# Constant multiplications on TensorE in the pauses of the first and the last tile of a two-layer recurrent block

**Profile.** One profiled execution on the slowest core, in us unless ns is written; L12 is line 12 of the kernel. 1 busy time (PEld: TensorE's weight loads), 2 busy tenths in 40 slices (PEclk: granted clock), 3 DMA queues, 4 the chain that ended last, 5 costly groups with the idle time before them and its releaser, 6 DMA issues. The chain is left out here.

```text
span 1034.4 us, 13864 instructions
## 1 busy us (share of the span) xinstructions
PE 947.9 (92%) x5232; PEld 656.7 (63%) x5232; DVE 672.2 (65%) x1143; ACT 306.5 (30%) x470; POOL 300.3 (29%) x196
## 2 busy tenths in 40 slices
PE   3986899999999999999999999999999999989567
PEld 2674478755867578755867578755867578646534
DVE  3326873789448873789478974788458874778340
ACT  2043123441044313431144314331144314232101
POOL 0423321343015431343015431343015431341000
PEclk9697699999999999999999999999999999989768
DMA  9200000000000001300011110000000000000000
GB/s 353 99 0 1 0 2 1 0 1 1 0 0 0 0 1 60 138 2 2 1 41 42 41 43 1 1 1 21 0 0 0 0 22 1 1 0 22 1 1 20
DMA packets 4768, 23.74 MB, mean 23 GB/s; under 512 B 560, under 2 KB 1200, under 8 KB 2544
## 3 DMA queue, kind: packets, MB, share of 16 engines
q1 hardware_dynamic: 4720, 23.08, 5.9%
HBM read 20.98 MB, written 2.10 MB: 22 GB/s over the span
## 5 line engine op out<-in xcount | busy, mean ns | idle before, releaser
L251 POOL TENSOR_TENSOR MX<-MX,XA 128x1024 f32<-128x1024 f32 x40 | 86.8, 2178 | 280.5 <-DVE MX L933 179.0
L283 POOL TENSOR_TENSOR PR<-RB,KB 128x512 f32<-128x512 f32 x80 | 98.6, 1243 | 138.3 <-PE EX L622 57.9
L622 PE MATMUL EX<-PR,CONST 128*128 128x512 f32 x160 | 87.6, 649 | 14.1 <-DVE QB L978 6.8
L978 DVE TENSOR_TENSOR QB<-EX,VB 128x512 f32<-128x512 f32 x112 | 77.0, 688 | 34.7 <-PE EX L622 31.8
L1058 DVE TENSOR_TENSOR ST<-EX,CONST 128x512 f32<-128x512 f32 x64 | 41.9, 687 | 53.8 <-PE EX L632 53.5
L277 POOL TENSOR_TENSOR PR<-RB,KB 128x512 f32<-128x512 f32 x16 | 37.8, 2380 | 126.6 <-DVE SQ L886 90.8
L987 DVE TENSOR_REDUCE RD<-QB 128x64 f32<-128x512 f32 (+2 forms) x104 | 71.4, 686 | 3.6
L310 POOL TENSOR_TENSOR X<-X,MX 128x1024 f32 (+1 forms) x8 | 18.9, 2361 | 175.9 <-DVE MX L1001 175.9
L505 PE MATMUL PT<-MX,Wk 128*128 128x256 f32 x256 | 65.5, 403 | 0.0
L505 PE MATMUL PO<-MX,Wfk 128*128 128x256 f32 x256 | 60.6, 392 | 4.2 <-DVE MX L900 4.2
L514 PE MATMUL PO<-Wo,XM 128*128 128x512 f32 x128 | 59.5, 619 | 4.0 <-DVE XM L1102 4.0
(11 more groups left out here) (132 smaller groups left out, 1800.2 us busy)
## 6 DMA issues: line engine op xcount, KB each, us to landing
Wk<-squares SPq DMA_DIRECT2D x2, 1024.0 KB, 7.3
Wv<-squares SPq DMA_DIRECT2D x2, 1024.0 KB, 8.8
Wr<-squares SPq DMA_DIRECT2D x2, 1024.0 KB, 8.1
Wg<-squares SPq DMA_DIRECT2D x2, 1024.0 KB, 9.0
Wo<-squares SPq DMA_DIRECT2D x2, 1024.0 KB, 11.4
Wfk<-squares SPq DMA_DIRECT2D x2, 1024.0 KB, 12.3
Wfr<-squares SPq DMA_DIRECT2D x2, 1024.0 KB, 13.3
Wfv<-squares SPq DMA_DIRECT2D x2, 1024.0 KB, 14.2
```

The lines of the kernel that those rows point to most:

```text
L251: nc.gpsimd.tensor_tensor(mx[:, :, :, :], mx[:, :, :, :], XA[:, :, :, 1:T + 1], ALU.add).then_inc(s["mixed"], 1)
L283: nc.gpsimd.tensor_tensor(o[:, :].rearrange("p (k t s) -> p k t s", t=h, s=h), r.unsqueeze(3).broadcast_to(shape), k.unsqueeze(2).broadcas ...
L622: last = nc.tensor.matmul(EX[c % 2][:, :], HEAD, PR[BUFFER[c]][:, :], start=True, stop=True)
L978: nc.vector.tensor_tensor(out[:, :].rearrange("p (k t s) -> p k t s", t=h, s=h), EX[c % 2][:, :].rearrange("p (k t s) -> p k t s", t=h, s= ...
```

**Old kernel.**

| | before |
|---|---|
| time, median of 3 runs | 1026.38 us (1025.95 to 1028.07) |
| the profiled execution: its time, its span | 1036.21 us, 1034.4 us |
| mean granted TensorE clock over the span | 0.952 |
| PE busy | 947.9 us (92%) |
| DVE, ACT, POOL busy | 672.2, 306.5, 300.3 us |
| PE busy of 100 us, in 150 to 250 us | 98.35 us, clock 1.00 |
| PE busy of 10 us, clock, in 40 to 50 us | 9.46 us, 0.66 |
| the same in 90 to 100 us | 7.12 us, 0.66 |
| the same in 110 to 120 us | 10.00 us, 0.50 |
| the same in 980 to 990 us | 6.72 us, 0.52 |
| the same in 1000 to 1010 us | 5.84 us, 0.50 |
| PE idle before the second half of `mix_r_g` in the first tile | 1.75 us |
| PE idle before `turn_a(1)` | 4.12 us |
| PE idle in 130 to 134 us | 2.03 us, clock then 0.72 (132 to 134 us) |

**Computes.**

```python
xa = ln(x)                                     # layer norm 1
sx = shift(xa) - xa
t = tanh((xa + sx * maa_x) @ maa_w1)           # low-rank mixing, 5 outputs
xw, xk, xv, xr, xg = (xa + sx * (maa_j + t_j @ maa_w2_j) ...)
w = exp(-exp(time_decay + tanh(xw @ dec_w1) @ dec_w2))
r, k, v, g = xr @ Wr, xk @ Wk, xv @ Wv, silu(xg @ Wg)
def step(s, r, k, v, w):                       # scanned over time, 32 heads of 16
    a = k[:, None] * v[None, :]
    return w[:, None] * s + a, r @ (u * a + s)
y = groupnorm(out) * g
x1 = x + y @ Wo
xc = ln(x1)                                    # layer norm 2
x = x1 + sigmoid(xr2 @ Wfr) * (square(relu(xk2 @ Wfk)) @ Wfv)
```

**Modification.** A helper multiplies `IDENT` (as weights) with the 256 columns of `CONST` (`IDENT` and `HEAD`) a given number of times into half of bank PT or PO (256 of its 512 columns), which nothing reads before it is written anew. The calls wait for no semaphore and set none. In `tile` they stand in the branch that only the last tile takes (29 matmuls); the other calls are in the straight code of the first tile (28 matmuls). `sum_pairs(0, 0, 5)` is cut in two around one of them.

```diff
+            def keep_busy(bank, count):
+                for _ in range(count):
+                    nc.tensor.matmul(bank, IDENT, CONST[:, 0:2 * P], start=True, stop=True)
...
                     project(m, ln, F_V, "Wv", PT, "v_ready", HALVES[1])
+                else:
+                    keep_busy(PT[:, 0:2 * P], 12)
                 pe.wait_ge(s["gnormed"], n + 1)
...
                     project(m, ln, F_R, "Wr", PM, "r_ready", HALVES[0])
+                else:
+                    keep_busy(PT[:, 0:2 * P], 5)
                 pe.wait_ge(s["gated"], n + 1)
...
                     pe.wait_ge(s["mix_scaled"], (m + 1) * 2 * NF)
+                else:
+                    keep_busy(PT[:, 0:2 * P], 6)
                 turn_c(n)
...
                     sum_pairs(m, 0, 2)
+                else:
+                    keep_busy(PT[:, 0:2 * P], 6)
                 pe.wait_ge(s["fk_in"], n + 1)
...
             pe.wait_ge(s["const_loaded"], 32)
+            keep_busy(PO[:, 0:2 * P], 4)
             turn_a(0)
+            keep_busy(PO[:, 0:2 * P], 6)
             hidden(0, 0)
...
             mix_r_g(0, 0)
+            keep_busy(PO[:, 0:2 * P], 2)
             mix_r_g(0, 1)
...
             pe.wait_ge(s["r_copied"], 1)
+            keep_busy(PO[:, 0:2 * P], 6)
             turn_a(1)
             pe.wait_ge(s["state_done"], 1)
-            sum_pairs(0, 0, 5)
+            sum_pairs(0, 0, 4)
+            keep_busy(PO[:, 0:2 * P], 10)
+            sum_pairs(0, 4, 5)
             turn_v(0)
```

**After the run.** New time over old: 0.9897, so faster.

| | before | after |
|---|---|---|
| time, median of 5 runs each | 1026.38 us (1024.24 to 1028.54) | 1015.14 us (1014.32 to 1018.73) |
| ratio, with its 95% interval | | 0.9897 (0.9872 to 0.9922) |
| the profiled execution: time, span | 1036.21 us, 1034.4 us | 1017.07 us, 1015.3 us |
| mean granted TensorE clock | 0.952 | 0.978 |
| PE busy | 947.9 us | 955.2 us |

The change takes 11.2 us off the median. TensorE does more work than before and the span is shorter.

A forecast was written before the change was run, and what follows sets the result against it. TensorE was taken as the bound mid-kernel, with its waits and clock falls costing time in the first and last tile; of 16.4 us in all, about two thirds, 11 us, gave 1015.5 us, range 1009 to 1022.5 us.

The forecast's parts named there:

- The last tile: 7.3 us less: In the last tile, Wfk saves 2.9 us, Wo 2.6 and each group of eight transposes 0.9: 7.3 us.
- With the pauses filled down to idle times of 1.1 to 2.1 us, the clock stays up: Last tile: 12, 5, 6 and 6 constant matmuls leave idle 2.1, 1.1, 1.4 and 1.5 us, so no clock fall.
- The first tile: up to 9.1 us from the three filled pauses: First tile: up to 3.1 us around Wk, 2.7 behind turn_a(1)'s pause, up to 3.3 behind the 6.35 us pause.
- Two thirds of the sum of 16.4 us, 11 us: First and last tile give 16.4 us together; 11 taken, for VectorE and GpSimd pacing and possible clock falls in remaining gaps.
- Nothing was put down for the start: Start of the first tile, up to the hidden matmuls: the prediction listed no saving there.
- The other side: constant matmuls at 1.2 GHz overrun the pauses: Pauses of 3.28 and 6.35 us: fillers at 0.88 us each overrun, adding about 3.5 us, near 1030; slower: chance 0.06.

**Why the prediction was right in its total and not in all of its steps.**

The main cause of the 11.2 us (1026.38 to 1015.14 us, ratio 0.9897) is TensorE's clock. With its pauses in the first and the last tile filled, TensorE runs the work behind them at 2.4 GHz instead of 1.2 GHz. With the same 57 instructions at the same places, but 16 columns instead of 256 each, the kernel took 1026.42 us, a ratio of 0.9985 (0.9960 to 1.0010), and its Wo and Wfk took 9.65 and 9.97 us as before; with the whole change they take 7.13 and 7.17 us. The page of the kernel before shows the mark of it: clock digits 9697699 at the front and 9768 at the end, and 9 in the middle.

The prediction forecast 1015.5 us. Its steps, one by one:

- **The last tile: 7.3 us less.** The mechanism held; the size held in the traces and was too large by time. It is a chain in which TensorE waits for VectorE and VectorE for TensorE, so each microsecond off a matmul group moves the end. The stretch from the last PO multiplications with OE to the end went from 64.5 to 58.4 us in the profile (6.1 less), and to 57.5 us (7.0 less) with the last tile's matmuls alone. Timed, those alone gave a ratio of 0.9964, that is 3.7 us with an interval of 0.9 to 6.5, which leaves the 7.3 us outside. Wo and Wfk came to 7.13 and 7.17 us, forecast as 7.0 and 7.07.
- **With the pauses filled down to idle times of 1.1 to 2.1 us, the clock stays up.** This did not hold every time. In the last tile, idle 2.22 us behind the twelve constant matmuls met a fall of the clock in one profiled execution and none in two others, so the transposes behind it took 1.92 us in the one and 1.09 us in the others. The fall cost little (the stretch to the end was 58.4 us with it and 57.5 us without), as the clock was back ahead of Wo. The Trainium skill, page "TensorE: Matmul & The Clock Gate", section "What's actually happening", says that the monitor's window is "free-running" and does not start anew with the kernel. That the same gap comes out either way fits this; no run here tests it.
- **The first tile: up to 9.1 us from the three filled pauses.** Wk went from 9.70 to 7.17 us; in the profile that pause, the one ahead of the second layer-norm transposes and the 6.35 us pause together took the lead over the kernel before from 3.6 us (at the second half of the mixing matmuls for r and g) to 12.0 us (behind the hidden matmuls of tile 1), 8.4 us. Timed, the first tile's matmuls alone gave a ratio of 0.9927, that is 7.5 us (4.1 to 10.9).
- **Two thirds of the sum of 16.4 us, 11 us, because VectorE and GpSimd pace part of the first tile and the clock may still fall in one of the remaining gaps.** This step failed in its first reason, and that its number came out is luck. In the two traces nothing was held back: the spans differ by 19.1 us, more than 16.4, and the 13.0 us won in the first tile reach the last tile whole. The second reason came true, but the fall in the last tile cost only some 0.9 us. What the record shows for the smaller timed gain is this. The rows came from an execution of 1036.2 us at a mean clock of 0.952, while most executions of that same kernel take 1024 to 1031 us at 0.967 to 0.957; they lose less to the clock, so they have less to win. Where they lose less is shown in one place only. With the last tile's matmuls alone, the profiled execution reached the last tile 5.7 us earlier than that of the kernel before, ahead of any change, and 4.3 us of it lay in the last tile but one, 3.0 us of these in state products that ran at the full clock instead of 1.2 GHz. No execution of the kernel before near its median was traced, so the rest is open.
- **Nothing was put down for the start.** In the trace the matmuls of the hidden layer fell from 3.75 to 1.97 us, and the second half of the mixing matmuls for r and g started 3.6 us earlier. The clock column reads 1.00 there although the engine ran at half speed. In time no gain was found: with the ten constant matmuls of the start alone the kernel took 1026.39 us (ratio 0.9989, 0.9968 to 1.0010), and without them but with all others 1017.49 us (ratio 0.9890).
- **The other side: constant matmuls at 1.2 GHz overrun the pauses.** It did not come. At 1.2 GHz for part of them, the five ahead of Wo took 3.21 us and left 0.28 us of the pause, so this was the closest. The price was a little low: the first four constant matmuls of the kernel, at 1.2 GHz, took 0.94 us each and not 0.88.

Left open is why the profiled execution of the kernel before was one of its slowest (1036.2 and 1036.3 us) both times it was taken.

**What to carry to other kernels.**

Where a chain of short TensorE steps waits for other engines, look up the granted clock of the work behind each wait: a group of matmuls that takes 9.97 us there and 7.07 us elsewhere has up to 2.9 us to give, and constant matmuls into a dead bank, fitted to each pause, get most of it. Count a filler by its time at 1.2 GHz as well (0.94 us here for one of 256 columns in fp32, against 0.44 us), so that it still fits if the clock has fallen. Before pricing such a change from rows, hold the profiled execution's time against the timed ones: here it was 10 us above the median, as much as the whole gain.

**What the runs showed of the hardware.**

The clock's record reads 1.00 from the start of the span, but the matmuls say otherwise. In the kernel before eight transposes at 11 us took 1.94 us, against 1.09 at the full clock, and the hidden matmuls at 18 us 3.75 us, against 1.89 to 1.97 us. With constant matmuls put ahead of them, the hidden matmuls took 1.97 us at the same place, with the DMA engines as busy (a share of 1.05 against 1.03 in the window of 18 to 20 us). So TensorE began at 1.2 GHz, and the clock column stands at 1.00 until its first recorded change. The Trainium skill, page "TensorE: Matmul & The Clock Gate", section "What's actually happening", says that "the default state is throttled, and activity releases the throttle", and the transposes agree.

Executions of one kernel spread by more than 6 us, in steps: of the 53 of the kernel before, many lie near 1024.4, 1026.3, 1028.5 and 1030.7 us, with mean clocks of about 0.967, 0.965, 0.962 and 0.957. From the first to the last of these, 0.010 of mean clock goes with 6.3 us.

The clock also stayed at 1.2 GHz from about 110 to 128 us of the kernel before, where TensorE was busy 10.00 us of the 10 us from 110 to 120 us, some 6 us of them with matmuls of 32 rows. Why it stayed down was not tried.

The stretch from `Wo` of the last tile but one to the last multiplications with OE, which no run changed, took 91.1 us in the profiled executions of the kernels before and after and 86.8, 87.3 and 88.2 us with the last tile's constant matmuls alone, with the ten at the start alone and with all but those ten. In the longest ones its state products of 64 rows, behind idle 1.38 us, took 3.3 us, and in the shortest 2.05 us at the full clock.
